# Gathering 49 of 1564 edge columns as rows of x beside the table stage

## The chip, the cores and the metric

The kernel runs on one core of a Trainium2 chip. The metric is the device time of one execution in microseconds (us). The engines are PE (TensorE, matmul), PEld (its weight load), DVE (VectorE), ACT (ScalarE), POOL (GpSimd) and SP (SyncE, which only issues DMAs here). PE's granted clock is a share of 2.4 GHz, with levels at 1.2 and 2.4 GHz.

## The reference

N = 6250 nodes with D = 256 features, E = 200000 edges sorted by `dst`, all in float32.

```python
h = relu(layernorm(x))                                   # eps 1e-5
e = relu((h[dst] - h[src]) @ theta_w.T + theta_b + h[src] @ phi_w.T + phi_b)
x = x + where(isfinite(segment_max(e, dst)), segment_max(e, dst), 0)
h = relu(layernorm(x))
aggr = segment_sum(edge_weight[:, None] * h[edge_col], edge_row) + (1 + eps) * h
       # edge_row is src, edge_col is dst: here the edges are not in order of their segment
g = relu(relu(aggr @ W1 + b1) @ W2 + b2)
x = x + (g - mean(g)) * scale / sqrt(var(g) + 1e-10) + offset
```

Since h[dst] @ theta_w.T does not depend on the edge, the first layer's maximum over the edges of a node needs only the maximum of h[src] @ (phi_w - theta_w).T.

## The kernel before

The nodes lie in NB = 49 blocks of 128 rows, treated in NP = 25 pairs. The edges lie in 128 partitions of CP = 1564 consecutive edges; "column k" is edge k of every partition.

*Table stage.* SP loads x in seven groups into `x_sb`, with the weights. For each pair VectorE takes the moments, ScalarE the root and the relu of the normed rows, TensorE turns the block and multiplies it by `wb_t` (phi - theta), ScalarE evacuates the product into `rows_n`, and SP stores it to `table_b` in HBM (L323, semaphores `rows_stored`). Between stores 8, 10 and 12 SP loads `src`, `dst` and the edge weights once more in the sort's layout (`load_records`). GpSimd makes constants, waits for an x group, and loads `dst`, `src`, one column of `dst` and seven small parameter tensors (L404 to L415).

*First fold.* GpSimd waits until the whole table is stored. Then for each column k an indirect DMA (L426) gathers 128 rows of `table_b` by `src_i[:, k]` into a ring `gring` of SLOTS x BATCH = 16 columns; before batch n of four columns it waits until batch n - 4 is folded. VectorE folds column after column (L1046): state k = max(state k-1 + keep0[k], row k), into a ring `sring` of 16 columns, where keep0 is 0 within a run of equal `dst` and -3e38 at a new one. SP stores every four states, 512 KB, to HBM (L347).

*Beside the first fold.* After each fold VectorE does one piece of other work. From column LEAD = 8 on, eight columns (PIECES) make one unit of a sorting network over the edges for the second layer: a unit is a compare stage (pieces 2 to 6, with two copies by ScalarE, `partner` and the values, L530 and L534) or a turn (transposes on TensorE L728, copied back by ScalarE L542). Three units make the side work on one node block i: in part 0 ScalarE norms the block into `hst` and TensorE turns it, in part 1 ScalarE copies the turned block and TensorE multiplies it by `wa_t` (theta), in part 2 ScalarE evacuates the result into `a_sb[:, i]`, and TensorE searches and ScalarE counts where each node's run of edges ends (`find_piece`, `count_piece`: four pieces). The engines' queues are strictly in program order, with semaphores between them. All of this side work is wanted only after the fold.

*Then* the states are mended across partitions, GpSimd gathers each node's last state (`nodes`, L451), VectorE and the others make x, norm it and multiply it by W1 (`w1_sb` shares the place of `wb_t`) into `table_hw`; a second fold of 1564 gathers from that table (L468), weighted by ScalarE, follows, and a second mend, gather and product with W2.

Everything that the change touches is in the table stage and the first fold, and in the place of the `w1` load.

Of the kernel before, what the change touches and what calls it, by code (L numbers as in the profile page):

```python
# [17 lines left out]
RECORDS_AT = 8  # L18
LEAD = 8
# [57 lines left out]
def two_gnn_layers(nc, x, src, dst, edge_weight, theta_w, theta_b, phi_w, phi_b,  # L77
# [19 lines left out]
    assert 3 * NB + 8 <= len(UNITS) and 6 * NB + 8 <= NBATCH  # L97
    MAIN = CJ - 1
# [14 lines left out]
    with ctx:  # L113
# [51 lines left out]
        root_warm = sb("root_warm", [P, 1])  # L165
        cols = sb("cols", [P, 2, 6])
# [45 lines left out]
        edges_loaded, rows_loaded, w1_loaded, w2_loaded = (sem(f"{n}_loaded") for n in ("edges", "rows", "w1", "w2"))  # L212
        records_loaded, records_padded = sem("records_loaded"), sem("records_padded")
# [63 lines left out]

        def stored_upto(phase, j):
# [21 lines left out]
        def _(sp):  # L300
            x_blocks = x[0:NFULL * P, :].rearrange("(t p) d -> p t d", p=P)
            for g in range(GROUPS):
# [5 lines left out]
            sp.wait_ge(filled, 1)  # L308
# [27 lines left out]

            sp.wait_ge(spare_made, 2)
# [15 lines left out]
            sp.wait_ge(s_product, NB)  # L353
# [20 lines left out]
        def _(pool):  # L374
# [6 lines left out]

            pool.memset(x_sb[:, NFULL, :], 0.0).then_inc(filled, 1)
            pool.memset(dst_i, PAD).then_inc(filled, 1)
            pool.memset(src_i[:, :], 0).then_inc(filled, 1)
# [16 lines left out]
            pool.wait_ge(x_loaded[GROUPS - 2], 16)  # L401
            pool.wait_ge(filled, 4)
            for tile, array in ((dst_i, dst), (src_i, src)):
                pool.dma_start(tile[0:PFULL, 0:CP], array[0:PFULL * CP].rearrange("(p k) -> p k", k=CP))\  # L404
                    .then_inc(edges_loaded, 16)
                pool.dma_start(tile[PFULL:P, 0:PREST], array[PFULL * CP:E].rearrange("(p k) -> p k", p=1))\
                    .then_inc(edges_loaded, 16)
            with nc.allow_non_contiguous_dma(reason="one element per partition"):
                pool.dma_start(first_i[1:P, 0:1], dst[0:(P - 1) * CP].rearrange("(p k) -> p k", k=CP)[:, CP - 1:CP])\
                    .then_inc(edges_loaded, 16)  # L410
# [65 lines left out]
        def _(act):  # L476
# [68 lines left out]
            for u, unit in enumerate(UNITS):  # L545
# [5 lines left out]
                if i < NB and part == 0:  # L551
                    if i:
                        act.wait_ge(s_turned, i)
# [671 lines left out]
```

## Time and profile before

| | us |
|---|---|
| median of 3 runs | 4229.17 (4226.24 to 4234.09) |
| profiled execution | 4229.66 |
| its span | 4227.8 |

```profile
PE 1069.0 (25%) x2805; PEld 583.7 (14%) x2805; DVE 2610.8 (62%) x4998; ACT 1611.3 (38%) x3462; POOL 3111.5 (74%) x3261
```

```profile
DVE  6988787877877877777664444444444444433337
ACT  4333434333433332222254444444444444333335
POOL 3777777777777777777667777777777777777775
```

The first fence has each engine's busy time, its share of the span and its instructions. The second cuts the span in 40 slices of 105.7 us; a digit is the busy share in tenths. GpSimd is at the same 7 from the second slice to the last but one, with a dip at slices 20 and 21, where the node rows are made. The first fold lies in the slices up to 20, the second from 21 on; VectorE is fuller in the first, since the sort runs beside it, and fullest in its second to fourth slices.

### The profile page before, as it was taken

The numbers are of one execution on the slowest core, as the hardware profiler recorded it, in microseconds if no ns is written. First come the engines' busy times: TensorE is split into PE (matmuls) and PEld (weight loads), VectorE is DVE, ScalarE is ACT, GpSimd is POOL, SyncE is SP. The second block draws the span as 40 slices with busy tenths as digits, with TensorE's granted clock in tenths as the row PEclk, the third lists the DMA queues.
The fourth block names the chain that finished last, engine by engine and source line by source line (L and its number), as shares of the span: only waits on it lengthen the run. The fifth ranks groups of instructions, "written<-read, shape, count | busy, mean of one in ns | idle before, by whom it ended". The sixth has DMA issues, their size and how long they took to land.

```text
span 4227.8 us, 22002 instructions
## 1 busy us (share of the span) xinstructions
PE 1069.0 (25%) x2805; PEld 583.7 (14%) x2805; DVE 2610.8 (62%) x4998; ACT 1611.3 (38%) x3462; POOL 3111.5 (74%) x3261
## 2 busy tenths in 40 slices
PE   5334434343434341000151112121212121100006
PEld 4112212121212120000130000000000000000004
DVE  6988787877877877777664444444444444433337
ACT  4333434333433332222254444444444444333335
POOL 3777777777777777777667777777777777777775
PEclk8555555555555555555575555555555555555558
DMA  6666666666666666666656666666666666666664
GB/s 211 203 205 208 208 206 204 209 208 203 211 204 211 204 205 209 207 208 204 198 179 210 211 211 210 209 209 210 209 210 210 211 210 210 209 209 209 210 210 143
DMA packets 304605, 869.68 MB, mean 206 GB/s; under 512 B 66150, under 2 KB 100363, under 8 KB 304457
## 3 DMA queue, kind: packets, MB, share of 16 engines
q0 software_dynamic: 155712, 425.70, 34.5%
q1 hardware_dynamic: 144969, 439.28, 28.6%
q10 hardware_dynamic: 3776, 3.31, 0.2%
q14 instruction: 125, 1.02, 0.1%
q8 instruction: 23, 0.38, 0.0%
HBM read 436.81 MB, written 431.21 MB: 205 GB/s over the span
## 4 chain that ended last, share of the span: by engine, by line
POOL 53%; issue 26%; DVE 11%; DMA 7%; PE 2%; ACT 0%; DVEq 0%; POOLq 0%; SPq 0%; ACTq 0%
POOL gring L468 33%; POOL gring L426 20%; DMA gring<-table_b,src_i 6%; DVE sring L1046 4%; DVE valbuf L1030 2%; DVE valbuf L1034 2%; PE partner L663 1%; POOL gring L451 1%; DVE swap L1015 1%; DVE bn L836 0%; PE found L658 0%; DMA table_b<-rows_n 0%; DMA gring<-states,last_i 0%; DVE sring L1200 0%; DMA gring<-table_hw,keybuf 0%
## 5 line engine op out<-in xcount | busy, mean ns | idle before, releaser
L426 POOL DMA_INDIRECT gring<-table_b,src_i x1564 | 1514.9, 969 | 525.6 <-issue 441.8
L468 POOL DMA_INDIRECT gring<-table_hw,keybuf x1564 | 1480.0, 946 | 492.8 <-issue 474.4
L1046 DVE SCALAR_TENSOR_TENSOR sring<-sring,keep,gring 128x256 f32<-128x256 f32 x1564 | 749.4, 479 | 394.3 <-DMA gring<-table_b,src_i 362.2
L705 PE MATMUL found<-listf,pick 128*128 128x512 f32 (+1 forms) x784 | 517.1, 809 | 1386.0 <-DVE pick L905 1205.8
L1138 DVE SCALAR_TENSOR_TENSOR sring<-sring,valbuf,swap 128x256 f32<-128x256 f32 x780 | 374.9, 481 | 594.0 <-ACT swap L613 571.1
L613 ACT ACTIVATE swap<-gring,valbuf 128x256 f32<-128x256 f32 x780 | 325.2, 462 | 585.5 <-DMA gring<-table_hw,keybuf 585.5
L1138 DVE SCALAR_TENSOR_TENSOR sring<-sring,valbuf,partner 128x256 f32<-128x256 f32 x392 | 188.3, 480 | 537.9 <-ACT side_mm L613 530.8
L705 PEld LDWEIGHTS found<-listf,pick 128*128 128x128 f32 x784 | 204.2, 289 | 1722.5 <-DVE pick L905 1236.8
L530 ACT ACTIVATE partner<-keybuf 128x832 f32<-128x832 f32 (+3 forms) x173 | 149.3, 864 | 747.1 <-DVE keybuf L1024 622.5
L613 ACT ACTIVATE partner<-gring,valbuf 128x256 f32<-128x256 f32 x392 | 171.0, 468 | 604.2 <-DMA gring<-table_hw,keybuf 604.2
L534 ACT ACTIVATE valbuf<-valbuf 128x1664 f32<-128x1664 f32 x171 | 271.6, 1588 | 288.6 <-DVE valbuf L1034 288.6
L512 ACT ACTIVATE found<-found,node_half 128x512 f32<-128x512 f32 (+1 forms) x392 | 213.5, 545 | 93.4 <-PE found L705 91.5
L1030 DVE COPY_PREDICATED valbuf<-swap,valbuf 128x832 f32<-128x832 int32 (+3 forms) x173 | 226.4, 1310 | 0.0
L1034 DVE COPY_PREDICATED valbuf<-swap,valbuf 128x832 f32<-128x832 int32 (+3 forms) x173 | 225.4, 1304 | 0.0
L658 PE MATMUL found<-ident,sring 128*128 128x128 f32 x298 | 51.6, 298 | 610.5 <-DVE sring L1138 468.4
L663 PE MATMUL side_mm<-wa_t,hst 128*128 128x256 f32 x196 | 99.8, 663 | 385.4 <-ACT hst L559 385.4
L1138 DVE SCALAR_TENSOR_TENSOR sring<-sring,valbuf,side_mm 128x256 f32<-128x256 f32 x392 | 188.5, 481 | 14.0
L1015 DVE TENSOR_TENSOR swap<-keybuf,partner 128x832 f32<-128x832 f32 (+3 forms) x173 | 170.4, 986 | 0.7
L1024 DVE TENSOR_TENSOR keybuf<-keybuf,partner 128x832 f32<-128x832 f32 (+3 forms) x173 | 169.1, 978 | 0.0
L1020 DVE TENSOR_TENSOR keybuf<-keybuf,partner 128x832 f32<-128x832 f32 (+3 forms) x173 | 168.7, 976 | 0.0
L613 ACT ACTIVATE side_mm<-gring,valbuf 128x256 f32<-128x256 f32 x392 | 167.6, 457 | 0.0
L728 PE MATMUL partner<-ident,keybuf 128*128 128x128 f32 x286 | 67.0, 410 | 361.2 <-DVE keybuf L1024 360.3
(170 smaller groups left out, 1651.9 us busy)
## 6 DMA issues: line engine op xcount, KB each, us to landing
states<-sring SPq DMA_DIRECT2D x782, 512.0 KB, 3.0
gring<-table_b,src_i POOLq DMA_INDIRECT x1564, 3.0
gring<-table_hw,keybuf POOLq DMA_INDIRECT x1564, 3.1
table_b<-rows_n SPq DMA_DIRECT2D x24, 256.0 KB, 3.1
table_hw<-a_sb SPq DMA_DIRECT2D x24, 256.0 KB, 2.5
out_x<-sring SPq DMA_DIRECT2D x24, 256.0 KB, 2.7
x_sb<-in_x SPq DMA_DIRECT2D x6, 896.0 KB, 10.2
gring<-states,last_i POOLq DMA_INDIRECT x98, 3.0
```

The source lines that it names most:

```text
L426: pool.indirect_dma_start(gring[:, k % (SLOTS * BATCH), :], None, table_b, bass.IndirectOffsetOnAxis(ap=src_i[:, k:k + 1], axis=0)).then_i ...
L468: pool.indirect_dma_start(gring[:, k % (SLOTS * BATCH), :], None, table_hw, bass.IndirectOffsetOnAxis(ap=idx1[:, k:k + 1], axis=0)).then_i ...
L512: last = act.activation(piece, piece, ACT.Sign, bias=node_half[:, t:t + 1], scale=-1.0, accum_out=signs[:, t, m:m + 1])
L534: act.activation(moved[:, :], vals[:, :], ACT.Copy).then_inc(vals_copied, 1)
L613: last = act.activation(weighted_row(n, s), gring[:, k % (SLOTS * BATCH), :], ACT.Copy, scale=weight[:, k:k + 1])
L705: pe.matmul(found[q % 2][:, 0:w], pick[:, t % 2, :], listf[:, lo:lo + w], start=True, stop=True)\
L1015: last = dve.tensor_tensor(scratch(swap, at, width, length), lo, scratch(partner, at, width, length), ALU.is_gt)
L1024: last = dve.tensor_tensor(lo, lo, scratch(partner, at, width, length), ALU.min)
L1030: last = dve.copy_predicated(m_hi, scratch(swap_i, at, width, length), v_lo)
L1034: last = dve.copy_predicated(m_lo, scratch(swap_i, at, width, length), v_hi)
L1046: dve.scalar_tensor_tensor(sring[:, k % (SLOTS * BATCH), :], sring[:, (k - 1) % (SLOTS * BATCH), :], keep0[:, k:k + 1], gring[:, k % (SLOT ...
L1138: dve.scalar_tensor_tensor(sring[:, k % (SLOTS * BATCH), :], sring[:, (k - 1) % (SLOTS * BATCH), :], keep1[:, k:k + 1], weighted_row(n, k ...
```

## The change

For 49 columns, RAW = {8 + 8 * (3j + 4) + 2: j} = 42, 66, ..., 1194, rows of x itself are gathered instead of rows of `table_b`. GpSimd does so while the table is made, into `a_sb[:, j]`. The rows are then normed and multiplied by `wb_t` in the first fold, in the side work of block j, one evacuation ahead of the fold that uses them: VectorE takes the moments of the gathered rows (part 0, pieces 0, 1 and 7), ScalarE the root (part 0) and the normed rows (part 1), TensorE turns them (part 1) and multiplies them (part 2), ScalarE evacuates them into `a_sb[:, j]` (next part 0). The block's own product with `wa_t` is shifted by one to two units, and its evacuation waits for the fold of column RAW j, whose place it takes. GpSimd's table gathers number 1515, in 379 batches of table columns; the states' batches stay.

`src` is loaded first, after the first x group; `dst` after 25 of the 49 gathers. The seven small parameter loads go from GpSimd's queue to SP's, behind the table stores, and `w1` is loaded after the first fold, since `wb_t` is in use up to there.

```diff
+EDGES_AT = 24
+    RAW = {LEAD + PIECES * (3 * j + 4) + 2: j for j in range(NB)}
+    TABLE_COLS = [k for k in range(CP) if k not in RAW]
+    NGATHER = -(-len(TABLE_COLS) // BATCH)
+    FIRST_OF = {k: n // BATCH for n, k in enumerate(TABLE_COLS) if n % BATCH == 0}
+    SLOT_OF = {k: n % (SLOTS * BATCH) for n, k in enumerate(TABLE_COLS)}
```

SP, after the table stores, and then after the first fold's state stores:

```diff
+            for tile, array in ((b1_rows[:, :], b1), (off_rows[:, :], offset), (scale_rows[:, 0, :], scale),
+                                (scale_rows[:, 1, :], scale), (eps1[:, :], eps)):
+                sp.dma_start(tile, array.partition_broadcast(P)).then_inc(rows_loaded, 16)
+            for tile, array in ((bias_a[:, 0, :], theta_b), (bias_a[:, 1, :], phi_b)):
+                sp.dma_start(tile, array.rearrange("(a d) -> a d", a=1)).then_inc(rows_loaded, 16)
...
-            sp.wait_ge(p_product, NP)
-            sp.dma_start(w1_sb[:, :, :], w1.rearrange("(k p) d -> p k d", p=P)).then_inc(w1_loaded, 16)
...
-            sp.wait_ge(s_product, NB)
+            sp.wait_ge(s_product, 2 * NB)
+            sp.dma_start(w1_sb[:, :, :], w1.rearrange("(k p) d -> p k d", p=P)).then_inc(w1_loaded, 16)
```

GpSimd; the old loads of `dst`, `src`, the column of `dst` and the seven small tensors go from here:

```diff
-            pool.wait_ge(x_loaded[GROUPS - 2], 16)
             pool.wait_ge(filled, 4)
+            pool.wait_ge(x_loaded[0], 16)
+            load_edges(src_i[:, :], src, src_loaded)
+            pool.wait_ge(src_loaded, 32)
+            pool.sem_inc(waited, 1)
+            for k, j in RAW.items():
+                pool.indirect_dma_start(a_sb[:, j, :], None, x, bass.IndirectOffsetOnAxis(ap=src_i[:, k:k + 1], axis=0))\
+                    .then_inc(raw_gathered, 16)
+                if j == EDGES_AT:
+                    load_edges(dst_i, dst, edges_loaded)
...
-            for n in range(NBATCH):
+            for n in range(NGATHER):
                 if n >= SLOTS:
-                    pool.wait_ge(folded[0], (n - SLOTS + 1) * BATCH)
+                    pool.wait_ge(folded[0], batch_columns(n - SLOTS)[-1] + 1)
                 pool.sem_inc(waited, 1)
-                for k in range(n * BATCH, (n + 1) * BATCH):
+                for k in batch_columns(n):
                     pool.indirect_dma_start(
-                        gring[:, k % (SLOTS * BATCH), :], None, table_b,
+                        gring[:, SLOT_OF[k], :], None, table_b,
```

ScalarE, in unit u of the sort, with i, part = divmod(u, 3):

```diff
+            for r in range(RING):
+                act.wait_ge(rows_stored[r], 16 * len(range(r, NP, RING)))
...
+                    act.wait_ge(raw_stat, 2 * i + 2)
+                    act.activation(raw_std[:, :], raw_mv[:, 1:2], ACT.Sqrt, bias=ln_eps[:, 0:1]).then_inc(raw_root, 1)
+                if 0 < i <= NB and part == 0:
+                    evac_job(2 * (i - 1), a_sb[:, i - 1, :])
+                    copy_job(2 * i - 1)
+                if i < NB and part == 1:
+                    act.wait_ge(raw_ready, i + 1)
                     if i:
+                        act.wait_ge(s_turned, 2 * i)
+                    act.activation(hst[:, 0, :], a_sb[:, i, :], ACT.Relu, bias=raw_ln[:, 1:2], scale=raw_ln[:, 0:1])\
+                        .then_inc(s_norm, 1)
+                if 0 < i <= NB and part == 2:
+                    act.wait_ge(folded[0], LEAD + PIECES * (3 * i + 1) + 3)
+                    evac_job(2 * i - 1, a_sb[:, i - 1, :])
+                if i < NB and part == 2:
+                    copy_job(2 * i)
+                    act.wait_ge(s_turned, 2 * i + 1)
                     normal(hst[:, 0, :], i).then_inc(s_norm, 1)
```

TensorE (`turn_job` is the two transposes of `hst`; `product_job(q, i)` multiplies by `wb_t` for even q, by `wa_t` with the biases for odd q):

```diff
+                if i < NB and part == 1:
+                    turn_job(2 * i)
+                if i < NB and part == 2:
+                    product_job(2 * i, i)
+                    turn_job(2 * i + 1)
+                if 0 < i <= NB and part == 0:
+                    product_job(2 * i - 1, i - 1)
```

VectorE, `raw_moments` in part 0 of each of the 49 blocks, and the fold:

```diff
+            def raw_moments(j, piece):
+                if piece == 0:
+                    if j == 0:
+                        dve.wait_ge(raw_gathered, 16 * NB)
+                    dve.sem_inc(dve_waited, 1)
+                    dve.bn_stats(raw_bn[:, :], a_sb[:, j, :]).then_inc(raw_stat, 1)
+                if piece == 1:
+                    dve.wait_ge(raw_stat, 2 * j + 1)
+                    dve.sem_inc(dve_waited, 1)
+                    dve.bn_aggr(raw_mv[:, :], raw_bn[:, :]).then_inc(raw_stat, 1)
+                if piece == 7:
+                    dve.wait_ge(raw_root, j + 1)
+                    if j:
+                        dve.wait_ge(s_norm, 2 * j - 1)
+                    dve.reciprocal(raw_ln[:, 0:1], raw_std[:, :]).then_inc(raw_inverse, 1)
+                    dve.wait_ge(raw_inverse, j + 1)
+                    dve.scalar_tensor_tensor(raw_ln[:, 1:2], raw_mv[:, 0:1], -1.0, raw_ln[:, 0:1], ALU.mult, ALU.mult)\
+                        .then_inc(raw_ready, 1)
...
+                if k in RAW:
+                    dve.wait_ge(s_evac, 2 * RAW[k] + 1)
+                    row = a_sb[:, RAW[k], :]
+                else:
+                    if k in FIRST_OF:
+                        dve.wait_ge(gathered[0][FIRST_OF[k] % SLOTS], batch_landed(FIRST_OF[k]))
+                    row = gring[:, SLOT_OF[k], :]
...
                 dve.scalar_tensor_tensor(sring[:, k % (SLOTS * BATCH), :], sring[:, (k - 1) % (SLOTS * BATCH), :],
-                                         keep0[:, k:k + 1], gring[:, k % (SLOTS * BATCH), :],
-                                         ALU.add, ALU.max).then_inc(folded[0], 1)
+                                         keep0[:, k:k + 1], row, ALU.add, ALU.max).then_inc(folded[0], 1)
```

## Rows read from the trace of the kernel before

**Rows 1.** The page's chain that ended last, by engine.

```profile
POOL 53%; issue 26%; DVE 11%; DMA 7%; PE 2%; ACT 0%; DVEq 0%; POOLq 0%; SPq 0%; ACTq 0%
```

**Rows 2.** The first fold's gather line: durations (ns), starts, idle before (us, times), waiters.

```profile
L426 POOL DMA_INDIRECT gring<-table_b,src_i x1564: 942/947/2333, 76.6 to 2066.8; - x196
...
  issue: 441.8, 1450
  DMA table_b<-rows_n: 49.3, 1
  DVE sring L1046: 34.4, 113
...
  DVE sring L1046: 362.2, 236
```

**Rows 3.** Busy us by engine in a stretch (PE, PEld, DVE, ACT, POOL), clock, DMA share, GB/s.

```profile
185.00:285.00 100.00, 30.52 (x56) 14.58 (x56) 89.65 (x137) 36.31 (x59) 76.24 (x79) 0.56 0.62 203
```

**Rows 4.** VectorE's waits in 185 to 285, then 485 to 585: us, times, longest.

```profile
DVE sring L1046 <- DMA gring<-table_b,src_i: 8.5, 8, 1.9
...
DVE sring L1046 <- DMA gring<-table_b,src_i: 20.5, 13, 2.8
```

**Rows 5.** Timeline at the first table gather: start, us, instruction, [idle before <- releaser].

```profile
75.66 1.79 DVE L880 TENSOR_TENSOR keep<-listf 128x1564 f32<-128x1564 f32 x1
76.56 2.33 POOL L426 DMA_INDIRECT gring<-table_b,src_i  x1 [49.34 <-DMA table_b<-rows_n]
```

**Rows 6.** Timeline of GpSimd in the table stage.

```profile
5.98 0.29 POOL L398 TENSOR_SCALAR_AFFINE_SELECT wrap<-wrap 128x128 f32<-128x128 f32 x1
...
21.93 0.57 POOL L404 DMA_DIRECT2D src_i<-in_src  x1
```

**Rows 7.** Landing of the first x load, issued at 0.75.

```profile
DMA to landing us min/median/max: 5.2/5.2/5.2
```

**Rows 8.** DMA issues: size and median us to landing.

```profile
gring<-table_b,src_i POOLq DMA_INDIRECT x1564, 3.0
...
src_i<-in_src POOLq DMA_DIRECT2D x1, 775.9 KB, 8.1
```

**Rows 9.** The node gathers' line, which runs beside a layer norm.

```profile
L451 POOL DMA_INDIRECT gring<-states,last_i x49: 942/948/1430, 2087.0 to 2151.7; - x49
```

**Rows 10.** Stretches of the table stage and after it, columns as in rows 3.

```profile
4.00:8.00 4.00, 0.00 (x0) 0.00 (x0) 3.16 (x6) 0.00 (x0) 1.73 (x10) 1.00 1.07 375
...
48.00:52.00 4.00, 4.00 (x24) 3.54 (x23) 2.95 (x14) 3.19 (x9) 0.00 (x0) 1.00 1.03 307
64.00:68.00 4.00, 4.00 (x24) 3.59 (x23) 1.91 (x8) 3.41 (x8) 0.00 (x0) 1.00 0.28 100
80.00:84.00 4.00, 0.00 (x0) 0.00 (x0) 0.00 (x0) 0.00 (x0) 3.02 (x4) 0.50 0.36 110
```

**Rows 11.** What ScalarE's evacuations in the table stage waited for: us, times.

```profile
  DMA table_b<-rows_n: 4.1, 2
```

**Rows 12.** Groups by line: count, busy us, mean ns, idle before; first three from 0 to 76.

```profile
L483 ACT ACTIVATE sring<-x_sb,ln 128x256 f32<-128x256 f32 x49 | 26.5, 588 | 0.0
L836 DVE BATCH_NORM_STATS2 bn<-x_sb 128x6 f32<-128x256 f32 x49 | 17.8, 405 | 0.0
...
L840 DVE BATCH_NORM_AGGREGATE mv<-bn 128x2 f32<-128x6 f32 x49 | 6.2, 164 | 0.1
...
L559 ACT ACTIVATE hst<-side_tp 128x256 f32<-128x256 f32 x49 | 18.1, 370 | 0.0
```

**Rows 13.** Timeline of the helpers: a partner copy, a product, a partner copy after a turn.

```profile
253.59 0.87 ACT L530 ACTIVATE partner<-keybuf 128x832 f32<-128x832 f32 x1 [6.01 <-DVE keybuf L990]
...
479.25 2.07 PE L663 MATMUL side_mm<-wa_t,hst 128*128 128x256 f32 x4 [11.87 <-ACT hst L559]
...
496.50 0.88 ACT L530 ACTIVATE partner<-keybuf 128x784 f32<-128x784 f32 x1 [1.61 <-issue]
```

**Rows 14.** Timeline: the first product with W1.

```profile
2101.41 3.62 PE L663 MATMUL partner<-wb_t,gring 128*128 128x256 f32 x8
```

More of the change, by code:

```diff
@@ L408, in _ @@
-            with nc.allow_non_contiguous_dma(reason="one element per partition"):
-                pool.dma_start(first_i[1:P, 0:1], dst[0:(P - 1) * CP].rearrange("(p k) -> p k", k=CP)[:, CP - 1:CP])\
-                    .then_inc(edges_loaded, 16)
-            for tile, array in ((b1_rows[:, :], b1), (off_rows[:, :], offset), (scale_rows[:, 0, :], scale),
-                                (scale_rows[:, 1, :], scale), (eps1[:, :], eps)):
-                pool.dma_start(tile, array.partition_broadcast(P)).then_inc(rows_loaded, 16)
@@ L414, in _ @@
-            for tile, array in ((bias_a[:, 0, :], theta_b), (bias_a[:, 1, :], phi_b)):
-                pool.dma_start(tile, array.rearrange("(a d) -> a d", a=1)).then_inc(rows_loaded, 16)
+            pool.wait_ge(x_loaded[0], 16)
[7 more added lines that the diff above has]
+                    load_edges(dst_i, dst, edges_loaded)
+                    with nc.allow_non_contiguous_dma(reason="one element per partition"):
+                        pool.dma_start(first_i[1:P, 0:1], dst[0:(P - 1) * CP].rearrange("(p k) -> p k", k=CP)[:, CP - 1:CP])\
+                            .then_inc(edges_loaded, 16)
+                    pool.sem_inc(waited, 1)
@@ L712, in shift_counts, with turn_job, product_job @@
                 pe.matmul(found[0][:, 0:NB], wrap[:, :], cum[:, 0:NB], start=False, stop=True).then_inc(cum_shifted[l], 1)
+            def turn_job(q):
+                pe.wait_ge(s_norm, q + 1)
+                if q:
+                    pe.wait_ge(s_copied, q)
+                turn(side_tp, hst[:, 0, :]).then_inc(s_turned, 1)
+            def product_job(q, i):
+                pe.wait_ge(s_copied, q + 1)
+                if q == 0:
+                    pe.wait_ge(gate_made[0], 1)
+                else:
+                    pe.wait_ge(s_evac, q)
+                if q % 2 == 0:
+                    product(side_mm[:, 0:D], hst[:, 1, :], wb_t).then_inc(s_product, 1)
+                else:
+                    product(side_mm[:, 0:D], hst[:, 1, :], wa_t, True)
+                    pe.matmul(side_mm[:, 0:D], ones[0:1, :], bias_a[:, 0, :], start=False, stop=False)
+                    pe.matmul(side_mm[:, 0:D], ones[0:1, :], bias_a[:, 1, :], start=False, stop=True).then_inc(s_product, 1)
             pe.wait_ge(rows_loaded, 16 * 7)
@@ L1058, in _ @@
                     t, part = divmod(u, 3)
+                    if t < NB and part == 0:
+                        raw_moments(t, piece)
                     if t < NB and part == 1 and piece == 1:
```

62 lines of the change are left out of this document (26 added, 36 removed).

## The prediction

> **What bounds the kernel now.** I read the page's chain first: 53% of it is GpSimd and 26% more "issue" time [rows 1]. Two stages of 1564 gathers fill the time; the change touches the first, the fold over `table_b`. The rows of the gather line show what paces it: 1564 gathers start between 76.6 and 2066.8, so one per 1990.2 / 1563 = 1.273 us, with a minimum of 942 and a median of 947 ns, and GpSimd's idle time before them is "issue" in 1450 cases; the 113 cases put down to the fold are 0.3 us each, which is the same 0.30 us that stands before every gather, so GpSimd never really waits for VectorE [rows 2]. VectorE waits for gathers: 362 us in 236 waits [rows 2]. So GpSimd's issue of one instruction per column is the bound, and VectorE has 362 / 1564 = 0.23 us per column to spare, 5.5 us per 24 columns. That slack is uneven: 8.5 us in 185 to 285, where VectorE is busy 89.65 us of 100, and 20.5 us in 485 to 585 [rows 3, 4]. While the table is made (0 to 76.6) GpSimd does next to nothing: it waits 49.3 us for the last table store [rows 2].
>
> **What is removed.** 49 gathers leave the stage: one in every 24 columns from column 42 to 1194. At the mean pace that is 49 x 1.273 = 62.4 us. The 26 ns by which the mean pace exceeds 947 ns + 0.30 us are gathers lengthened while VectorE does something particular: the first took 2.33 us beside a 1.79 us compare [rows 5]. If those belong to VectorE's instructions, whose number stays, they don't leave with the gathers and the saving is 49 x 1.247 = 61.1 us. The rows fit the second better (median 947, a few long ones), but cannot exclude the first; I take 61.8. The Trainium skill (SBUF — State Buffer, Who interferes with whom) says that a copy or `tensor_scalar` of VectorE can hold the port pair that it shares with GpSimd, and the other then blocks entirely. By that rule it is 61.1 us, by the proportional reading 62.4; the rows with one long gather among equal ones agree with the rule.
>
> **Where the 49 gathers go: into the table stage.** GpSimd's constants are done at 5.98 + 0.29 = 6.3 us and the first x group has landed 5.2 us after its issue under 1 us [rows 6, 7]. It then issues the two `src` loads, 0.57 us each, and waits for them. `src` took 8.1 us to land, issued at 21.93 behind `dst` [rows 6, 8]; the first x group, not much larger, took 5.2. So `src` is there between 12.4 and 15.5 us; I take 15. 49 gathers follow at 1.247 us if undisturbed, 61.1 us, or at 1.35 us, the pace of the nearest rows with a layer norm running beside them (49 gathers from 2087.0 to 2151.7, 64.7 / 48 = 1.35, though part of that is VectorE's two-input adds, absent here) [rows 9]: 61 to 66 us. Three `dst` issues in the middle cost 3 x 0.57, with gaps 2 us. GpSimd is thus ready for `table_b` between 75.5 and 83.5 us.
>
> The other condition is the stored table, which was complete at 76.56. The data engines are full (share 1.07 and 1.03) around 4 to 8 us and 48 to 52 us, where x and the sort's records are loaded, and at 0.28 after them [rows 10]. Gathers alone take 0.36 of them at their steady pace [rows 10]. The last stretch has room (0.28 + 0.36); in the full stretches the table stores stand behind loads on SP's queue. ScalarE already waits 4.1 us for such stores in all [rows 11]. I reckon with 3 us more there, and with 2 us in the record stretch, where 12 us of full engines become about 17 and the ring of four pairs covers most of it; `dst` and the seven small loads leaving the stretch at 21 to 27 us give some back. The table is then complete near 81. Bounds are 76.6 (all hidden) and 90 (each full stretch stretched by 0.36, with no cover from the ring). Value taken: first table gather at 81, **4.4 us later than now**.
>
> **What is added in the fold stage.** Per raw column VectorE gets a moments pair, a reciprocal and a product: 0.41 + 0.16 by the same instructions in the table stage [rows 12], and for the two of one column the same 0.16 each, 0.89 us, 1.0 us with the waits between them: 49 us in all. It has 362 us of slack, of which 62 go with the gathers and 49 with this, so 251 stay: hidden on average, 5.5 - 1.27 - 1.0 = 3.2 us per 24 columns. Early it is tight: 8.5 us per 100 us is 2.6 per 24 columns against 2.3 needed. What lies between VectorE and GpSimd is the ring: GpSimd starts batch n when batch n - 4 is folded. From the last gather issue of that batch three batches of 5.1 us go by; less 3.0 - 1.3 us to its landing [rows 8] and some 4.5 us of folding, 9 us of lag cost nothing.
>
> ScalarE gets a relu (0.59), a copy and an evacuation (0.37 each) and a short root per 24 columns; it is busy 36 of 100 us [rows 3, 12]. Its queue order matters. In every third unit (part 2) the copy, the product on TensorE (2.07 us [rows 13], the mean granted clock being 0.56), the turn of the next block and then the four counts follow one another. In a unit like that before 253.59 the counts end 6.0 us before the next partner copy begins [rows 13]. The added steps move them by 0.4 + 2.1 + 0.7 (a turn, a third of the product) and 1.3 us, since the product cannot begin until ScalarE's copy of the values is done where the searches can now: 4.5 us. 1.5 us are left, and 24 columns with one gather less take 1.27 of them. So it just fits. In the nine part-2 units that are turns it does not: there the copy at 496.50 has 1.6 us of idle time before it [rows 13], so it begins 2.9 us late for VectorE's compare; the ring covers it. I take 1 us for all this, with 0 and 10 (one full ring of lag) as bounds.
>
> The raw column itself waits for `s_evac`, with every later fold queued behind it on VectorE. Its product is evacuated in unit 3j + 3 and folded in the third column of unit 3j + 4, eight columns or 10 us later: hidden. ScalarE's new wait for that fold, and for the stored table before the first sort stage, stand behind events that are past. The seven small loads go behind the last table store on SP, where 7 x 0.57 us delay the spare rows and nothing that is due before column 3; TensorE waits for them ahead of a unit that begins 20 us later. `w1` is loaded after the fold, whose last gather is issued at 2066.8, and the first product with it comes at 2101.41 [rows 2, 14]. Free; 0.4 us (0 to 1) for its traffic beside the mend's gather.
>
> **Sum.** 61.8 - 4.4 - 1.0 - 0.4 = 56 us. The profiled execution took 4229.66 us (span 4227.8), so it becomes 4173.7; the median of the runs, 4229.17, is 0.5 lower, hence 4173. The second stage stays as it is.
>
> **Rivals.**
> 1. *The table is late.* 0.36 of the engines is asked for while they are full, and x loads, records and table stores share one queue. First table gather at 90: 61.8 - 13.4 - 1.4 = 47 us, 4182. For it: shares of 1.07 and 1.03. Against: the bytes are few after 56 us. The Trainium skill (DMA: Bandwidth & Descriptors, Queues, rings and completion order) says each data engine takes turns between the queues that have work; by that rule the gathers take their part from x and the stores, which is this rival's mechanism.
> 2. *The helper chain.* The counts and the partner copy come late in each part-2 unit, not only in the turns, by about 2.5 us. In the first 300 us, where 2.6 us per 24 columns are free, and at the turns the lag outgrows the ring: some 25 us lost, 61.8 - 4.4 - 26 = 31 us, 4198. For it: the margin of 0.2 us above. Against: VectorE's 20 us per 100 later [rows 4].
> 3. *Slower.* The fold of each raw column arrives before its product. VectorE stalls w per raw column and absorbs 3.2; from w = 3.2 + 56 / 49 = 4.3 us on, the kernel is slower than before. One unit late would be 10.2 us: 49 x 7.0 = 343 us lost, about 4516. For it: eight hand-overs between three engines on a cycle of 24 columns. Against: eight columns of distance, and ScalarE at 36%.
> 4. *No effect.* The columns are paced by the traffic (a 512 KB store per four columns), not by the issue. Against: a data-engine share of 0.62 and a median of 947 beside a minimum of 942 ns [rows 2, 3]. 4229 plus or minus 5.
>
> **How the numbers follow.** Forecast 0.68, rival 1 0.12, rival 2 0.11, rival 3 0.05, rival 4 0.04. A difference of 0.2% (8.5 us) is about the least that can be told from none. Faster: the forecast and rivals 1 and 2, 0.91; slower 0.05; same 0.04. Range: low end 4229.2 - 62.4 less 3 us for the spread of runs (4226.2 to 4234.1), 4163; high end takes in rival 1 and most of rival 2, 4200.
>
> **What would show it.** The first gather from `table_b` at 78 to 84 us, its wait ended by the table or by nothing; 49 gathers before it from about 15 us, at 1.25 to 1.35 us; 1515 gathers in about 1928 us, at 1.273 us each; VectorE's waits for gathers near 250 us and GpSimd's for the fold only in pieces of 0.3 us. Longer pieces of those are rival 2; a fold line waiting for ScalarE's `a_sb` is rival 3. I'd be wrong if the pace per gather changes, since it multiplies 1515 times: 10 ns are 15 us.

## The result, and the profile after

The changed kernel took 4178.38 us (median of 4 runs, 4173.04 to 4182.93), the kernel before in the same comparison 4227.70 us (4 runs, 4223.13 to 4234.09): ratio 0.9887, 95% interval 0.9874 to 0.9899, so 49.3 us less. Forecast were 4173 and a gain of 56 us; the time lies in the range of 4163 to 4200. The step on the table stage was mis-sized, and this part is mainly about it.

The profiled executions are 4182.93 us (span 4181.1) after and 4229.66 us (span 4227.8) before: 46.7 us apart. The page of the kernel after gives busy time and share of the span:

```profile
span 4181.1 us, 23709 instructions
PE 1122.7 (27%) x3099; PEld 637.6 (15%) x3099; DVE 2630.8 (63%) x5194; ACT 1668.2 (40%) x3658; POOL 3113.1 (74%) x3254
```

Its chain that ended last answers to [rows 1]. GpSimd and "issue" are still 77% of it, the bound is the same:

```profile
POOL 50%; issue 27%; DVE 12%; DMA 8%; PE 2%; ACT 1%; SPq 0%; DVEq 0%; POOLq 0%; ACTq 0%
```

The rows of the fold's gather line (durations in ns; first and last start; idle before, in us and times, by what ended it; who waited) answer to [rows 2]:

```profile
L450 POOL DMA_INDIRECT gring<-table_b,src_i x1515: 942/949/2442, 85.9 to 2016.3; - x190
...
  issue: 426.1, 1398
  DVE sring L1126: 35.4, 116
  DMA table_b<-rows_n: 5.3, 1
...
  DVE sring L1126: 277.0, 203
```

Two things are read there. The fold goes from 85.9 to 2016.3, 1930.4 us where it was 1990.2: 59.8 us less. But it begins at 85.9 where it began at 76.6: 9.4 us of that are given back before the first column. GpSimd still waits for VectorE only in 116 pieces of 0.3 us, so no wait for VectorE or ScalarE holds it up. VectorE waits 277 us where it waited 362.

The line of the 49 gathers of x, in the table stage:

```profile
L433 POOL DMA_INDIRECT a_sb<-in_x,src_i x49: 942/949/1032, 17.7 to 79.7; - x49
...
  issue: 14.6, 48
  DMA src_i<-in_src: 9.7, 1
```

and in the timeline of GpSimd the first and the last of them, with the first gather of the fold:

```profile
17.69 1.03 POOL L433 DMA_INDIRECT a_sb<-in_x,src_i  x1 [9.75 <-DMA src_i<-in_src]
...
79.70 0.95 POOL L433 DMA_INDIRECT a_sb<-in_x,src_i  x1 [0.30 <-issue]
85.92 2.44 POOL L450 DMA_INDIRECT gring<-table_b,src_i  x1 [5.27 <-DMA table_b<-rows_n]
```

The 49 gathers are as short as any, but GpSimd then stands 5.27 us until the table is stored. The table is what was late, not the gathers.

The same sum for the whole span, from the starts of first and last gathers of both folds (the second fold's line, over `table_hw`, runs from 2169.2 to 4124.4 before, from 2118.9 to 4077.4 after): start of the first fold +9.4, first fold -59.8, node stage between the folds +0.2, second fold +3.3, rest +0.3, together -46.6. The second fold is the same program in both. The 3.3 us there are 1483.0 us of busy time in place of 1480.0 for the same 1564 gathers, by a median that is 949 in place of 947 ns.

Over all the profiles of this case that busy time lies between 1478.5 and 1485.2 us, so I take it for the spread from one execution to the next, and read stages, not totals, where less than 5 us matter. The start of the fold spreads as well: the four profiles below with the changed kernel's table stage have it at 84.3 to 86.3 us, and the two with the old table stage at 75.3 and 76.6. A difference of 1 to 2 us in one profile of it shows nothing.

**Why the table was late.** SP's queue in the stretch where the sort's records are loaded, before (start, duration, instruction):

```profile
46.25 0.83 SPq L315 DMA_DIRECT2D keybuf<-in_dst  x1
...
50.58 0.92 SPq L315 DMA_DIRECT2D valbuf<-in_edge_weight  x1
...
51.84 11.16 SPq L323 DMA_DIRECT2D table_b<-rows_n  x6
```

and after:

```profile
44.18 1.43 SPq L334 DMA_DIRECT2D keybuf<-in_src  x1
...
48.58 4.04 SPq L334 DMA_DIRECT2D keybuf<-in_dst  x1
...
54.81 6.68 SPq L334 DMA_DIRECT2D valbuf<-in_edge_weight  x1
...
61.83 2.01 SPq L342 DMA_DIRECT2D table_b<-rows_n  x3
```

The instructions are the same; issuing one of them took 0.77 (the first, at 42.09) to 0.92 us before and 1.43, 4.04 and 6.68 us after. While SP is held in that issue, the table stores behind it aren't even issued. The chain of waits runs through the issue of 4.04 us, and then through the landing of the store right behind it:

```profile
48.58 4.04 SPq L334
53.40 9.86 DMA table_b<-rows_n
```

The rows of that store were ready at 49.7 us, so the held issue cost it 3.2 us, and its landing of 9.9 us is more than twice that: before, the stores issued from 44 to 62 us landed after 3.1 us in the median and 5.3 at most. (In the repetition of this kernel further below the two pieces are 5.81 and 6.95 us.) The issue of 6.68 us is not in the chain. So the stage lost time by both, the held queue and the slower landing, and the landing was the larger part here.

ScalarE then waits for a free pair of `rows_n` (its waits in 0 to 88, in us, times, longest; [rows 11] had 4.1 in two):

```profile
ACT rows_n L528 <- DMA table_b<-rows_n: 9.9, 2, 5.5
```

and TensorE behind ScalarE (columns as in [rows 3]; beside [rows 10]):

```profile
32.00:36.00 4.00, 2.61 (x8) 2.26 (x9) 3.27 (x14) 2.99 (x8) 3.08 (x4) 0.50 0.70 213
...
60.00:64.00 4.00, 0.00 (x0) 0.00 (x0) 0.33 (x2) 1.14 (x3) 3.08 (x4) 0.80 1.09 378
64.00:68.00 4.00, 3.33 (x10) 2.88 (x11) 3.03 (x13) 2.27 (x6) 3.08 (x4) 0.50 1.09 387
```

The data engines are at 1.09 where they were at 0.28 in 64 to 68, since the records came so much later. TensorE does nothing in 60 to 64, and its granted clock, at 1.00 (2.4 GHz) in 40 to 60, is 0.50 (1.2 GHz) in 64 to 68. The same happened once before: after ScalarE's earlier wait of 4.5 us the clock is 0.50 in 32 to 36, where the kernel before has 1.00. So a pause is paid twice: ScalarE's waits grew from 4.1 to 9.9 us (+5.8), and the stage's 302 matmuls were busy for 62.13 us where before they were for 58.33 (+3.8). 9.6 us together, against the 9.4 us by which the fold begins later.

Where in the stage the 9.4 us arise is read from the evacuations of the products, one per pair of blocks. Here are the 9th, the 15th and the 19th, before:

```profile
40.35 0.60 ACT L504 ACTIVATE rows_n<-partner 128x512 f32<-128x512 f32 x1 [0.82 <-PE partner L663]
...
53.35 0.60 ACT L504 ACTIVATE rows_n<-partner 128x512 f32<-128x512 f32 x1 [0.41 <-PE partner L663]
...
62.01 0.60 ACT L504 ACTIVATE rows_n<-partner 128x512 f32<-128x512 f32 x1 [0.40 <-PE partner L663]
```

and after:

```profile
42.64 0.60 ACT L528 ACTIVATE rows_n<-partner 128x512 f32<-128x512 f32 x1 [0.41 <-PE partner L706]
...
55.63 0.60 ACT L528 ACTIVATE rows_n<-partner 128x512 f32<-128x512 f32 x1 [0.40 <-PE partner L706]
...
71.48 0.60 ACT L528 ACTIVATE rows_n<-partner 128x512 f32<-128x512 f32 x1 [0.49 <-PE partner L706]
```

The lag is 2.3 us at the 9th, still 2.3 at the 15th and 9.5 at the 19th. So the stretch of the x loads cost 2.3 us and the stretch of the records 7.2 (in the repetition 3.0 and 4.0).

Here are the rows of the whole stage, after (0 to 86) and of a second execution of the same kernel, further below called the repetition (0 to 85):

```profile
0.00:86.00 86.00, 62.13 (x302) 52.82 (x302) 50.29 (x189) 44.99 (x101) 54.91 (x74) 0.92 0.90 279
```

```profile
0.00:85.00 85.00, 61.25 (x302) 51.65 (x302) 51.58 (x192) 44.98 (x101) 55.50 (x74) 0.95 0.91 283
```

### The profile page after: what moved, and what is told of

It reads as the page before. It is cut to its first block, busy times and chain, and to the rows that moved or that the text cites. A ratio compares the mean times of both kernels' runs of the same rounds, so it can differ in the third digit from the quotient of the medians.

```text
span 4181.1 us, 23709 instructions
## 1 busy us (share of the span) xinstructions
PE 1122.7 (27%) x3099; PEld 637.6 (15%) x3099; DVE 2630.8 (63%) x5194; ACT 1668.2 (40%) x3658; POOL 3113.1 (74%) x3254
## 3 DMA queue, kind: packets, MB, share of 16 engines
q14 instruction: 133, 1.09, 0.1%
## 4 chain that ended last, share of the span: by engine, by line
POOL 50%; issue 27%; DVE 12%; DMA 8%; PE 2%; ACT 1%; SPq 0%; DVEq 0%; POOLq 0%; ACTq 0%
POOL gring L492 33%; POOL gring L450 15%; DMA gring<-table_b,src_i 6%; DVE sring L1126 6%; DVE valbuf L1086 2%; DVE valbuf L1090 1%; POOL gring L475 1%; DVE swap L1071 1%; PE partner L706 1%; DMA table_b<-rows_n 1%; PE found L748 1%; DMA gring<-states,last_i 0%; PE side_mm L706 0%; PE swap L791 0%; PE found L701 0%
## 5 line engine op out<-in xcount | busy, mean ns | idle before, releaser
L492 POOL DMA_INDIRECT gring<-table_hw,keybuf x1564 | 1483.0, 948 | 492.7 <-issue 475.3
L450 POOL DMA_INDIRECT gring<-table_b,src_i x1515 | 1469.8, 970 | 466.8 <-issue 426.1
L1126 DVE SCALAR_TENSOR_TENSOR sring<-sring,keep,gring 128x256 f32<-128x256 f32 x1515 | 724.3, 478 | 301.1 <-DMA gring<-table_b,src_i 277.0
L748 PE MATMUL found<-listf,pick 128*128 128x512 f32 (+1 forms) x784 | 471.8, 742 | 1195.4 <-DVE pick L961 1032.2
L748 PEld LDWEIGHTS found<-listf,pick 128*128 128x128 f32 x784 | 189.0, 274 | 1482.7 <-DVE pick L961 1038.2
L706 PE MATMUL side_mm<-wb_t,hst 128*128 128x256 f32 x196 | 96.9, 646 | 340.6 <-ACT hst L573 340.6
L1071 DVE TENSOR_TENSOR swap<-keybuf,partner 128x832 f32<-128x832 f32 (+3 forms) x173 | 170.4, 986 | 12.1 <-ACT partner L554 12.0
L1076 DVE TENSOR_TENSOR keybuf<-keybuf,partner 128x832 f32<-128x832 f32 (+3 forms) x173 | 168.8, 976 | 0.0
L1080 DVE TENSOR_TENSOR keybuf<-keybuf,partner 128x832 f32<-128x832 f32 (+3 forms) x173 | 168.7, 976 | 0.0
```

The source lines that it names most:

```text
L450: pool.indirect_dma_start(gring[:, SLOT_OF[k], :], None, table_b, bass.IndirectOffsetOnAxis(ap=src_i[:, k:k + 1], axis=0)).then_inc(gather ...
L492: pool.indirect_dma_start(gring[:, k % (SLOTS * BATCH), :], None, table_hw, bass.IndirectOffsetOnAxis(ap=idx1[:, k:k + 1], axis=0)).then_i ...
L748: pe.matmul(found[q % 2][:, 0:w], pick[:, t % 2, :], listf[:, lo:lo + w], start=True, stop=True)\
L1071: last = dve.tensor_tensor(scratch(swap, at, width, length), lo, scratch(partner, at, width, length), ALU.is_gt)
L1076: last = dve.tensor_tensor(hi, lo, scratch(partner, at, width, length), ALU.max)
L1126: dve.scalar_tensor_tensor(sring[:, k % (SLOTS * BATCH), :], sring[:, (k - 1) % (SLOTS * BATCH), :], keep0[:, k:k + 1], row, ALU.add, ALU. ...
```

## The experiments

The starts come from the gather lines of each profile; T0 is the first table gather, T1 the last, H0 the first gather of the second fold. The times come from the comparison with the kernel before on the same chip. Those without an interval ran once.

| kernel | T0 | T1 | T1 - T0 | H0 | time, us | before, us | ratio |
|---|---|---|---|---|---|---|---|
| before | 76.6 | 2066.8 | 1990.2 | 2169.2 | | | |
| after | 85.9 | 2016.3 | 1930.4 | 2118.9 | 4178.38 | 4227.70 | 0.9887 [0.9874, 0.9899] |
| repetition | 84.3 | 2014.3 | 1930.0 | 2115.7 | 4181.40 | 4228.78 | 0.989 [0.9874, 0.9907] |
| x gathers left out | 73.8 | 2001.3 | 1927.5 | 2104.3 | 4162.67 | 4224.95 | |
| `dst` later | 82.7 | 2014.1 | 1931.4 | 2116.9 | 4176.02 | 4224.95 | |
| x loads later | 84.4 | 2012.5 | 1928.1 | 2115.8 | 4174.81 | 4224.95 | |
| both later | 82.0 | 2014.0 | 1932.0 | 2115.6 | 4175.11 | 4224.95 | |
| both, `src` first | 78.8 | 2010.3 | 1931.5 | 2112.8 | 4183.75 | 4234.34 | 0.9882 [0.9865, 0.9898] |
| the same, again | 78.9 | 2010.9 | 1932.0 | 2114.4 | 4180.30 | 4228.78 | 0.9884 [0.9868, 0.9901] |
| 49 gathers skipped | 75.3 | 2004.8 | 1929.5 | 2108.6 | 4174.60 | 4234.34 | 0.9858 [0.9842, 0.9875] |
| one pad | 86.3 | 2024.6 | 1938.3 | 2126.9 | 4191.08 | 4234.34 | |
| three pads | 85.9 | 2071.7 | 1985.8 | 2174.7 | 4234.20 | 4234.34 | |

**1. The x gathers left out.** Is it their traffic that delays the table? A fill of `a_sb` stands in for them, so the 49 columns fold a wrong row.

```diff
-            for k, j in RAW.items():
-                pool.indirect_dma_start(a_sb[:, j, :], None, x, ...)
+            pool.memset(a_sb[:, :, :], 1.0).then_inc(raw_gathered, 1)
+            pool.wait_ge(p_evac, 12)
```

> The changed kernel without the 49 gathers of x rows: GpSimd fills a_sb with ones in one instruction instead, so the raw columns fold a wrong row; src is still loaded first, dst at about 48 us, the small loads on SP. Theory (the gathers take data-engine time from the x loads, the records and the table stores): ScalarE waits for table stores about 4 us instead of 9.9, SP's second record loads issue in under 1.5 us each instead of 4.0 and 6.7, and the first gather from table_b starts at 76 to 79 us instead of 85.9. Rival (the new order of the src, dst and small loads is what delays the stores): first table gather still at 83 us or later. The rest of the fold keeps its pace, 1.275 us per gather in the profile.

```profile
L450 POOL DMA_INDIRECT gring<-table_b,src_i x1515: 942/946/2333, 73.8 to 2001.3; - x190
...
  DMA table_b<-rows_n: 27.2, 1
```

```profile
L334 SPq DMA_DIRECT2D keybuf<-in_dst x1: 875/875/875, 43.5 to 43.5; - x1
L334 SPq DMA_DIRECT2D valbuf<-in_edge_weight x1: 3075/3075/3075, 47.8 to 47.8; - x1
```

The fold begins 12.1 us earlier than in the changed kernel, with SP's first two record loads at their old length (0.83 and 0.88 us), 2.8 us of ScalarE's waits for stores and 56.60 us of TensorE. Only the third record load was longer than expected, 3.08 us. So the traffic of the 49 gathers (49 x 128 rows of 1 KB, 6.4 MB) costs the table stage about 12 us (10.5 to 12.5 by the starts of 84.3 to 86.3). The start is even 2.8 us earlier than before (73.8 against 76.6; against the 75.3 of experiment 6 it is 1.5), which leaves 9.3 of the 12.1 us as what the change shows. In this kernel `dst` and the seven small loads have left the stretch at 21 to 27 us and nothing has come in their place; that they are the 2.8 us was not tried by itself. The Trainium skill (DMA: Bandwidth & Descriptors, Queues, rings and completion order) has each data engine take turns between the queues that have work; this pair of traces agrees: the three record loads take 1.43, 4.04 and 6.68 us with gathers on GpSimd's queue beside them, and 0.83, 0.88 and 3.08 without.

**2. `dst` later.** If each further load in the full stretch delays the stores, moving `dst` from behind the 25th to behind the 41st gather helps.

```diff
-EDGES_AT = 24
+EDGES_AT = 40
```

> The changed kernel with the dst load after 41 of the 49 gathers instead of 25. Theory (the second stall of 5 us at 60 us comes from dst, the records and the gathers asking at once): SP's record loads issue faster, that stall shrinks by 2 to 3 us (dst is 0.78 MB, 2.2 us at the 350 GB/s of the full stretches), first table gather at 82.5 to 84. Rival (the stall is SP's queue of three records alone): first table gather stays at 85.5 to 86.5.

T0 is 82.70, 3.2 us less than in the changed kernel and 1.6 below the lowest of its four profiles. And the wait for the table is gone (idle until, in us and times):

```profile
L450 POOL DMA_INDIRECT gring<-table_b,src_i x1515: 942/946/2017, 82.7 to 2014.1; - x190
...
  issue: 432.0, 1418
```

Now the other condition ends last, GpSimd's own gathers. Timelines of the same kernel, GpSimd and then VectorE:

```profile
79.55 2.84 POOL L433 DMA_INDIRECT a_sb<-in_x,src_i  x1 [0.30 <-issue]
82.70 0.95 POOL L450 DMA_INDIRECT gring<-table_b,src_i  x1 [0.30 <-issue]
```

```profile
79.17 1.79 DVE L936 TENSOR_TENSOR keep<-listf 128x1564 f32<-128x1564 f32 x1
...
81.30 0.98 DVE L1001 TENSOR_SCALAR keep<-keep 128x1564 f32<-128x1564 f32 x1
```

The long gather that stood first in the fold [rows 5] moves with VectorE's 1564-wide compare: here it is the last gather of x. It begins while the compare runs and ends at 82.39, 0.11 us after the 1564-wide `tensor_scalar` that follows the compare. In the kernels before and after, the long gather likewise ends 0.12 to 0.13 us after that `tensor_scalar`. So it belongs to this pair of instructions, wherever they fall, and not to the compare alone.

**3. x loads later.** The last three groups of x are loaded behind the first, fourth and seventh store.

```diff
-            for g in range(GROUPS):
+            for g in range(GROUPS - 3):
...
                 store_rows(table_b, ring(rows_n, j), j)
+                if j in (0, 3, 6):
+                    load_group(GROUPS - 3 + j // 3)
```

> The changed kernel with the last three x groups loaded from inside the store loop (after stores 0, 3 and 6) instead of all seven up front. Theory (the first stall, ScalarE's 5.5 us for the store issued at 20.5 us, is that store standing behind 3 MB of x on SP's queue): that stall is gone, src lands 2 to 4 us earlier than 17.4, the second stall stays or grows by 1 to 2 us; first table gather at 80 to 83. Rival (the stall comes from the gathers' own traffic, whatever stands in SP's queue): stall of the same 5 us, first table gather at 85 to 87.

T0 is 84.43 where 80 to 83 were expected. That is within the spread of the changed kernel, so nothing is shown to be gained, and `src` landed as late as before, at 17.3. The early wait became 2.5 us in all, but the one behind the record loads stayed (one of them held SP for 5.88 us), and ScalarE waited no less than after:

```profile
ACT rows_n L534 <- DMA table_b<-rows_n: 10.1, 4, 5.8
```

So thinning the first stretch seems to hand its transfers to the second. TensorE's 302 matmuls were busy 60.01 us: 1.7 us over before, with 6.0 us more of ScalarE's waits 7.7, against 7.8 in T0 (84.4 - 76.6).

**4. Both.**

> Both moves together. Theory: the table is complete at 78 to 81 us, and GpSimd's own 49 gathers (ready at 78 to 80) become the later condition; 5 to 7 us faster than the changed kernel, in all 54 to 56 us under the kernel before. Rival (the stage is short of data-engine time as a whole, so what is moved comes back later): table complete at 84 or later, nothing gained.

T0 is 82.02, and again GpSimd's own 49 gathers (17.4 to 80.8) end last; the last table store had landed at 77.4 us, where 78 to 81 were expected. ScalarE's waits are down to 5.7 us, the longest 1.6. Two conditions lie within a few us of each other, so the table stage can't be mended by the loads on SP alone; `src` has to come earlier too. The time isn't better than that of either alone (single runs).

**5. `src` first.** Its load is issued by GpSimd at about 2 us, right behind the fill of its own tile, on top of both moves.

```diff
+            chain(pool.memset(src_i[:, :], 0))
+            load_edges(src_i[:, :], src, src_loaded)
...
-            pool.wait_ge(x_loaded[0], 16)
-            load_edges(src_i[:, :], src, src_loaded)
```

> The changed kernel with three moves in the table stage: src loaded at about 2 us, right behind its memset; the last three x groups loaded from inside the store loop; dst after 41 gathers. With the last two moves alone GpSimd's own gathers were the later condition, from src's landing at 17.2 to 82.0 us. Theory: src lands at 9 to 12, the 49 gathers are issued by 74 to 77, the table is complete at 76 to 80 (its start is put off by up to 2 us by src's traffic), first table gather at 76 to 80: 6 to 9 us faster than the changed kernel, about 4170. Rival (the stage lacks data-engine time as a whole, so the table moves back as src moves forward): first table gather at 84 or later, no gain.

> The version with src, x and dst moved, again. In its first profile the first table gather started at 78.8 us instead of 85.9 and the last at 2010.3 instead of 2016.3. Theory: the 6 us in the trace are there in the time too, so it is 6 us (0.14%) faster than the changed kernel on the same chip, ratio to the kernel before 0.9873. Rival (the time gained in the table stage is given back, by lengthened gathers in the fold): within 2 us of the changed kernel.

The gathers of x now run from 13.2 to 75.5 and T0 is 78.8, and 78.9 in the second comparison: 5.4 us before the repetition of the changed kernel that ran beside it. Of that, 3.4 us are left at the last table gather (2010.9 against 2014.3), 1.3 at the second fold (2114.4 against 2115.7) and none in the span (4175.9 against 4175.5). The medians are 4180.3 and 4181.4, with intervals that overlap; 6 us were expected. So 5 us won in the table stage are seen there, in two profiles, and not in the time. Where they go isn't settled: T1 - T0 was 1930.0 in the repetition and 1932.0 here with gathers of 947 and 949 ns in the median, and the spread of a gather alone is of that size. But both profiles with the three moves have a shortest gather of 946 to 947 ns in the fold, and all the others 940 to 945, so that the moves themselves lengthen the gathers isn't excluded.

**6. 49 gathers skipped.** The other term by itself: the kernel before, folding the rows of `x_sb` in those 49 columns, with nothing put into the table stage; those columns lack their row.

```diff
+                if k in RAW:
+                    row = x_sb[:, RAW[k], :]
```

> The kernel before with the 49 raw columns' gathers simply left out: those columns fold a block of x_sb instead of their row, and nothing of the raw rows' work is there (so its output is wrong for them). It isolates the first term of the sum. Theory (each gather removed is worth its undisturbed 947 ns + 0.30 us, and the time by which VectorE lengthens gathers stays whole): first table gather at 76.6 as before, last start at 2066.8 - 61.1 = 2005.7, extra time over 947 ns per gather about 34 us as before (1514.9 - 1564 x 0.947); 61 us faster. Rival (proportional): 62.4. Rival (VectorE, the stores or the ring pace the fold): 30 us or less.

```profile
L439 POOL DMA_INDIRECT gring<-table_b,src_i x1515: 942/946/2337, 75.3 to 2004.8; - x190
```

1929.5 us, 60.7 less than before, and 59.7 by the medians. The gathers' busy time is 1469.2 us, so beyond the median of each kernel (946, 947 and 949 ns) there are 36.0 us here, 33.8 before and 32.1 after. That is nearer to the 61.1 us reading (the excess stays whole) than to the proportional 62.4, but the two lie 1.3 us apart and T1 - T0 of one and the same fold spreads from 1927.5 to 1932.0, so it isn't shown.

What lengthens a gather can be read from the starts. Of the changed kernel's 258 gathers that took over 30 ns more than the median, 243 had a fold instruction (L1126) running on VectorE 0.06 us after their start, and they end 0.82 us after that instruction. The sort's wide compares and min/max (L1071, L1076, L1080), which read one operand from PSUM (the memory that TensorE writes) and not from SBUF (where the other tiles lie), were running at that moment in 389 gathers and lengthened none. In the second fold, where the folded row comes from PSUM, the mean of a gather is 946 ns; in the first it is 969. The Trainium skill (SBUF — State Buffer, Who interferes with whom) says that VectorE and GpSimd share a port pair by an exclusive lock, and that a VectorE instruction with two SBUF inputs contends with a GpSimd instruction that reads SBUF; the traces agree, with the fold and with the compare of experiment 2, which both have two SBUF inputs.

**7. One and three pads.** How far is VectorE from being the bound? A 1564-wide reduction that nothing needs, 1.77 us, is put into each raw column's first piece once, and in another kernel three times.

```diff
                 if piece == 0:
+                    for m in range(1):
+                        dve.tensor_reduce(pad_out[:, m:m + 1], keep0[:, :], AX.X, ALU.add)
```

> The changed kernel with one extra reduction over 1564 columns on VectorE per raw column (1.78 us by the first run's reduction in the profile of before). In the profile of the changed kernel VectorE still waits 167 us for gathers between 385 and 1585, 4.1 us per 24 columns, but only 13 us after the first fold up to 385, 1.3 us per 24 columns. Theory (the fold is paced by GpSimd and the ring holds 9 us of lag): 0 to 3 us slower than the changed kernel. Rival (the raw columns' VectorE work is on the path): 49 x 1.78 = 87 us slower.

> The same with three reductions, 5.34 us per raw column. Theory: over the slack by 1.2 us in each of some 40 later periods and by 4.0 us in the first nine, less one ring of 9 us: 50 + 36 - 9 = 77 us slower than the changed kernel, about 4252, that is slower than the kernel before; GpSimd now shows real waits for the fold, several us long. Rival (on the path): 262 us slower. Rival (hidden anyway): none.

One pad: the fold takes 1938.3 us, 7.9 more than after, where 0 to 3 were expected. But GpSimd never waited for it:

```profile
POOL gring L451 <- issue: 426.5, 1399, 0.3
POOL gring L451 <- DVE sring L1130: 35.1, 115, 0.3
```

Those are the changed kernel's 35.4 in 116. What grew is the gathers' own duration (its page's row: busy us, mean ns, idle before; its minimum is 945 ns, where after has 942):

```profile
L451 POOL DMA_INDIRECT gring<-table_b,src_i x1515 | 1477.6, 975 | 467.5 <-issue 426.5
```

1477.6 in place of 1469.8, by a median that is 949 ns in both, so the growth is lengthened gathers: those over 30 ns above the median add up to 40.0 us, where the eight other profiles of this fold without pads have 31.2 to 38.0. The reductions don't lengthen a gather themselves: 69 gathers began during one here and 188 in the kernel with three, and none of them was lengthened. Whether they shift the folds onto more gathers, or this is spread, isn't settled by one profile. VectorE's waits in 85 to 385 are down to 5.9 us, so early on the slack is nearly used up.

Three pads: GpSimd does wait (us, times, longest).

```profile
POOL gring L451 <- DVE sring L1130: 94.4, 154, 6.4
```

The fold takes 55.4 us longer than after, where 77 were expected, and the time is that of the kernel before (4234.20 beside 4234.34). Of the 5.3 us that are added per raw column 55.4 / 49 = 1.1 are paid and 4.2 absorbed. 33.4 of the 94.4 us of waiting fall into the first 300 us, the stretch that the prediction called tight.

**8. The repetition.** The changed kernel itself, unaltered, beside the one of experiment 5.

> The changed kernel once more, unaltered, on the same chip and in the same rounds as the version with the three moves, since chips differ by some us. Expected 49 us under the kernel before, as measured first (ratio 0.9887), give or take 3.

T0 84.3, the fold 1930.0, GpSimd's wait for the table 4.1 us, ratio 0.989. The late start and the shorter fold both repeat.

## Why the prediction was right or wrong

By its own steps, in us (the kernel after and its repetition):

| step | forecast | measured |
|---|---|---|
| 49 gathers leave the fold | 61.8 (61.1 to 62.4) | 59.8, 60.2; skipped alone 60.7 |
| first table gather later | 4.4 (0 to 13.4) | 9.4, 7.7 |
| helpers | 1.0 (0 to 10) | 0 |
| `w1` | 0.4 (0 to 1) | 0 |

**The bound** was read rightly. One instruction per column on GpSimd paces the fold, at 1.27 us; its median and its issue gap hardly changed. **The first term** was 1 to 2 us too large. The lower reading (61.1) is nearer, and its reason, that the long gathers belong to VectorE's instructions, is borne out by experiment 6; but the 1.3 us between the two readings are within the spread of the fold.

**The table stage** is the step that failed in size: "3 us more there, and with 2 us in the record stretch, where 12 us of full engines become about 17 and the ring of four pairs covers most of it". It came to 9.4 and 7.7 us, and the fold began at 85.9 and 84.3, outside the 78 to 84 us that I gave as a sign. The 3 us for the first full stretch were about right (2.3 and 3.0 measured). The 2 us for the record stretch were the term that missed: 7.2 and 4.0. Two costs were missing there, and a relief had no number.
- I counted how long the full stretch becomes for the stores' bytes, but not that SP's queue is one line of instructions: its record loads were held for 4.04 and 6.68 us, and stores behind them weren't issued. Nor that a store issued into full engines lands later: 9.9 us for the one on the chain, where 5.3 was the longest before.
- The stop is paid again on TensorE: its clock fell to 0.50 after both of its pauses (in the repetition after the first), and the 302 matmuls took 3.8 and 2.9 us longer.
- "Give some back" was left without a number. With the gathers out the table is up to 2.8 us earlier than before, so their own cost is about 12 us, where the two terms add up to 5.

The mechanism of rival 1 is thus at work, but smaller than its 13.4 us: T0 lay between the forecast's 81 and the rival's 90. `src` landed at 17.4, not at 15 (9.4 us after its issue, where [rows 8] had 8.1), so GpSimd was done with its 49 gathers at 80.7 us, still within 75.5 to 83.5, at 62.0 / 48 = 1.29 us per gather.

**VectorE.** Its new instructions were sized well: 0.42 + 0.17 us for the moments. This is the group of the first of them in the fold (busy, mean ns, idle before):

```profile
L1098 DVE BATCH_NORM_STATS2 raw_bn<-a_sb 128x6 f32<-128x256 f32 x49 | 20.5, 418 | 0.0
L1102 DVE BATCH_NORM_AGGREGATE raw_mv<-raw_bn 128x2 f32<-128x6 f32 x49 | 8.5, 173 | 0.0
```

251 us of waits were to be left, 277.0 were. In 185 to 285 it is busy 93.30 us where [rows 3] has 89.65, and the ring covered that.

**The helpers** did what the step said, and it cost nothing (VectorE's waits in 85 to 2020):

```profile
DVE sring L1126 <- DMA gring<-table_b,src_i: 273.0, 202, 5.4
DVE swap L1071 <- ACT partner L554: 12.0, 7, 2.8
```

Nine late partner copies of 2.9 us were forecast and seven came, 2.8 us at most. GpSimd's waits for the fold stay at 0.3 us each, so the ring swallowed all of them; rival 2, which had them at every part-2 unit, is absent, and so is rival 3: no row of the fold waits for ScalarE's `a_sb`. Its break-even, w = 4.3 us per raw column, was too low: with 5.3 us added the kernel was level with before, since more than 3.2 us could be absorbed. Rival 4 falls by T1 - T0. **`w1`** cost nothing: from the last table gather to the first node gather it is 20.2 us in both profiles.

With the measured steps the sum is 60.0 - 8.5 = 51.5 us, and the comparisons gave 49.3 and 47.4. What remains, 2 to 4 us, is of the size of the spread of the second fold, which the change doesn't touch.

## What to carry to other kernels

Where the issue of instructions is the bound, a moved instruction gives about its undisturbed pace (here 0.947 + 0.30 us): 59.8 to 60.7 us for 49. Whether its share of what other engines lengthen comes on top is less than these runs can tell. Before filling an engine's idle time with transfers, look at what else the data engines carry there, and what stands in the same queue as the store that ends the stage: 49 gathers took about 12 us of the table stage, with a load held ahead of the stores and stores that landed later. How much slack a second engine has is best asked per stretch and by adding to its work: 277 us of waits looked like 5.7 us per raw column, 4.2 could be used, and the first 300 us gave out first.

## What was unexpected of the hardware

- An issue on SP's own queue is not of constant length. One and the same record load took 0.92 us at a data-engine share near 1.03 and 6.68 us where gathers kept the share at 1.04 to 1.13. Even without the gathers one took 3.08 us.
- The undisturbed duration of a gather differs between executions of the same stage: minimum 940 to 947 ns and median 946 to 949 in the folds. In the second fold's busy time, for 1564 gathers, that is up to 7 us (1478.5 to 1485.2), a good part of the spread of the times.
- Which gathers are lengthened is not a matter of how busy VectorE is: 1.77 us reductions lengthened none of 257 gathers that began beside them, the 0.48 us fold with both inputs in SBUF half of those that began beside it (243 of 486 after).
- Loading three of the seven x groups later did not bring `src` earlier (17.3 in place of 17.4), though it shares the engines with them; issuing it earlier did.
